# Layer norm, router, convolution kernel and choice of two experts in one stage: groups of tiles first, doublings second, choice last

**Profile.** The page is one execution under the profiler, slowest core; times in us unless marked ns, Lnnn a source line. Parts: engine busy times, 40 slices in busy tenths (PEclk is TensorE's granted clock), DMA queues, the critical chain, the costliest instruction groups (busy, mean ns, idle before and its releaser), DMA issues. The chain is left out here.

```text
span 1319.7 us, 27140 instructions
## 1 busy us (share of the span) xinstructions
PE 1151.9 (87%) x9434; PEld 826.9 (63%) x9434; DVE 895.3 (68%) x2749; ACT 674.5 (51%) x1087; POOL 746.1 (57%) x908
## 2 busy tenths in 40 slices
PE   0781499999999997999999996999769899999993
PEld 0560255555555554999999895777536576667773
DVE  7916788888888874666676662888874478863331
ACT  1661187777777774444444442555433255553330
POOL 2300478888888872455555552333328657626886
PEclk9895599999999998999999997999979999989997
DMA  9341400000000001222222222222339412254543
GB/s 315 141 162 39 172 22 26 25 27 27 27 26 26 27 26 38 62 67 72 72 69 69 65 71 68 64 64 60 118 86 279 129 38 61 77 208 68 76 53 30
DMA packets 90608, 104.04 MB, mean 79 GB/s; under 512 B 12876, under 2 KB 76044, under 8 KB 90380
## 3 DMA queue, kind: packets, MB, share of 16 engines
q1 hardware_dynamic: 69808, 75.13, 18.5%
q0 software_dynamic: 19968, 26.63, 8.6%
q10 hardware_dynamic: 732, 0.94, 0.2%
HBM read 55.52 MB, written 47.15 MB: 78 GB/s over the span
## 5 line engine op out<-in xcount | busy, mean ns | idle before, releaser
L842 ACT ACTIVATE probs<-ps 128x1024 f32<-128x1024 f32 x256 | 255.1, 1026 | 76.4 <-PE ps L752 76.4
L1050 POOL DMA_INDIRECT slots<-rowbuf,slots x192 | 194.5, 1013 | 65.8 <-issue 42.7
L1160 POOL DMA_INDIRECT y<-slot_y,where x144 | 150.9, 1048 | 142.0 <-DVE slot_y L1141 118.4
L1221 ACT ACTIVATE slot_h<-ps,own 128x256 f32<-128x256 f32 x288 | 120.6, 471 | 150.1 <-PE ps L1192 148.6
L1204 PEld LDWEIGHTS ps<-own,slot_h 128*128 128x128 f32 x1152 | 139.7, 192 | 4.0 <-ACT slot_h L1221 0.4
L1192 PE MATMUL ps<-slot_x,own 128*128 128x256 f32 x576 | 139.5, 385 | 2.2 <-DVE slot_x L1130 2.0
L1204 PE MATMUL ps<-own,slot_h 128*128 128x128 f32 x1152 | 140.2, 275 | 0.0
L768 PE MATMUL ps<-probs,vext 128*32 128x256 f32 x2048 | 136.9, 385 | 0.0
L1192 PEld LDWEIGHTS ps<-slot_x,own 128*128 128x128 f32 x576 | 104.5, 191 | 18.0 <-DVE slot_x L1130 6.6
L1637 POOL DMA_INDIRECT out<-xT,where x64 | 99.2, 1549 | 25.8 <-issue 18.3
L752 PE MATMUL ps<-q_stackT,k_stackT 32*128 32x256 f16 x1024 | 88.0, 275 | 0.5 <-ACT probs L842 0.2
(11 more groups left out here) (303 smaller groups left out, 2368.1 us busy)
## 6 DMA issues: line engine op xcount, KB each, us to landing
toeplitz<-conv_kernel SPq DMA_DIRECT2D x16, 1024.0 KB, 7.7
slots<-blank SPq DMA_DIRECT2D x26, 528.0 KB, 7.4
slot_rows<-slots SPq DMA_DIRECT2D x72, 132.0 KB, 2.2
routed<-y SPq DMA_DIRECT2D x32, 256.0 KB, 3.2
packs<-in_experts SPq DMA_DIRECT2D x1, 4624.0 KB, 14.4
packs<-in_experts SPq DMA_DIRECT2D x8, 578.0 KB, 7.0
xT<-slots SPq DMA_DIRECT2D x16, 264.0 KB, 2.8
out<-stream SPq DMA_DIRECT2D x16, 256.0 KB, 2.3
```

Source lines behind the costliest of these rows:

```text
L842: act.activation(probs[:, p % 4, :, :, :].rearrange("p j k t -> p j (k t)"), ps[:, 2 * (p % 2):2 * (p % 2) + 2, :], ACT.Exp, scale=DK ** - ...
L1050: return pool.indirect_dma_start(m["slot_dram"][layer], bass.IndirectOffsetOnAxis(ap=where, axis=0), m["rowbuf"][:, tile, :], None)
L1160: pool.indirect_dma_start(m["y_dram"][layer], bass.IndirectOffsetOnAxis(ap=where[:, j, h:h + 1], axis=0), y[:, j, h, :], None).then_inc(se ...
L1221: ins = act.activation(hidden[:, j % 2, k, :], ps[:, 2 * (j % 2) + k // 2, (k % 2) * LOT:(k % 2) * LOT + LOT], act_func, bias=own[:, j, P_ ...
```

**Timings so far.**

| what | value |
|---|---|
| time, median of 3 (lowest to highest) | 1328.55 us (1324.22 to 1329.76) |
| the profiled execution | 1321.64 us, span 1319.7 us |
| busy over the span | PE 1151.9, DVE 895.3, ACT 674.5, POOL 746.1 us |
| 60 to 80 us: busy PE, DVE, ACT | 18.95, 11.57, 15.54 us |
| 80 to 100 us: busy PE, DVE, ACT | 15.10, 0.00, 12.62 us |
| 101 to 136 us: busy PE, DVE, ACT | 4.41, 23.44, 3.83 us |

**Reference program.**

```python
xn = _layernorm(x)
# attention: a gate of each sequence and head
h = gelu(xn @ Wg1.T + bg1)
gate = sigmoid((h @ Wg2.T + bg2).mean(axis=1)) * sigmoid(g)
# experts: the router and the choice of two of eight
logits = relu(xn @ Wr1 + br1) @ Wr2 + br2
tg, ti = top_k(softmax(logits), 2)
tg = softmax(tg / 2)
...
# second layer: the kernel of the convolution, from parameters alone
P = exp(dtA[:, :, None] * arange(256))
K = 2.0 * einsum('hn,hnl->hl', Ct, P).real
```

**Modification.** The two functions become one, `first`, with one block and no barrier between them. VectorE measures and normalises all 16 groups in a row, then does doublings 0 to 2, waits for all logits, does the first two steps of the choice, doubling 3, the rest of the choice, the gate, the places, and the weights last. TensorE and ScalarE do all groups first; then the gate, the eight transposes of the powers, the counts (TensorE), and the four products. SyncE issues all clearing stores first and then stores the convolution kernel. x comes in 8 loads in place of 4. The gate's weights are loaded by ScalarE's queue at the start. `place`, `before` and `reached` lie in the memory of the doublings' buffer `cross`.

```diff
-        head(nc, a, m, out)
+        first(nc, a, m, out)
...
-        top2(nc, a, m)
...
-    LOADS = 4
-    FIRST = 4
+    LOADS = 8
+    COUNTS = (1, 2)
...
             for i, k in BLANK_CHUNKS:
-                if (i, k) == (1, 0):
-                    store_kernel(sp)
...
+            store_kernel(sp)
             sp.wait_ge(m["kernel_stored"], 16 * (1 + 8))
...
+            act.dma_start(wg2[:, :], a["wg2"]).then_inc(sem["rows_loaded"], 16)
+            act.dma_start(gb[:, :], a["gate_bias"]).then_inc(sem["rows_loaded"], 16)
...
             for g in range(GROUPS + 1):
                 if g < GROUPS:
                     take_xT(g)
-                if FIRST <= g < FIRST + 4:
-                    take_pair(2 * (g - FIRST))
-                    take_pair(2 * (g - FIRST) + 1)
-                if FIRST + 4 <= g < FIRST + 4 + ROUNDS:
-                    take_product(g - FIRST - 4)
                 if g >= 1:
                     activate(g - 1)
-            act.wait_ge(sem["rows_loaded"], 16)
+            act.wait_ge(sem["rows_loaded"], 48)
+            act.wait_ge(sem["gate"], 1)
+            act.activation(m["gate"][:, :], ps[:, 0, 0:B], ACT.Sigmoid, bias=gb[:, 0:1], scale=1.0 / T)
+            act.activation(gs[:, :], gb[:, 1:2], ACT.Sigmoid).then_inc(sem["gated"], 1)
+            act.wait_ge(sem["routed"], 1)
+            act.activation(z[:, :, :], z[:, :, :], ACT.Exp).then_inc(sem["weighed"], 1)
+            for q in range(QUADS):
+                take_pair(q)
+            act.wait_ge(sem["routed"], 2)
+            act.activation(v[2][:, :], v[2][:, :], ACT.Exp, scale=0.5).then_inc(sem["weighed"], 1)
+            for r in range(ROUNDS):
+                take_product(r)
...
             coefficients()
             measure(0)
             begin_powers()
-            measure(1)
-            normalise(0)
-            for i in range(3):
-                double(i)
-            measure(2)
-            normalise(1)
-            double(3)
-            dve.engine_nop().then_inc(sem["pair"], 1)
-            for g in range(3, GROUPS):
+            for g in range(1, GROUPS):
                 measure(g)
                 normalise(g - 1)
             normalise(GROUPS - 1)
+            for i in range(3):
+                double(i)
+            dve.wait_ge(sem["logits"], GROUPS)
+            choose_first()
+            double(3)
+            dve.engine_nop().then_inc(sem["pair"], 1)
+            choose_two()
+            dve.wait_ge(sem["gated"], 1)
+            c.did(ts(m["gate"][:, :], m["gate"][:, :], gs[:, :], None, ALU.mult))
+            place_two()
+            weigh_two()
...
-                if FIRST <= g < FIRST + 4:
-                    turn_pair(2 * (g - FIRST))
-                    turn_pair(2 * (g - FIRST) + 1)
-                if FIRST + 4 <= g < FIRST + 4 + ROUNDS:
-                    multiply(g - FIRST - 4)
                 if 1 <= g <= GROUPS:
                     make_hidden(g - 1)
                 if g >= 2:
                     make_logits(g - 2)
+            pe.wait_ge(sem["rows_loaded"], 48)
+            pe.wait_ge(sem["xT_ready"], GROUPS)
+            pe.wait_ge(sem["gelu_done"], GROUPS)
+            pe.matmul(ps[:, 0, 0:B], wg2[:, :], m["hsum"][:, :], start=True, stop=True).then_inc(sem["gate"], 1)
+            for q in range(QUADS):
+                turn_pair(q)
+            count(pe, m, sem, chosen, ones, COUNTS)
+            for r in range(ROUNDS):
+                multiply(r)
```

More of the change, by code:

```diff
@@ L190, in build, with first @@
             middle(nc, a, m, out)
-def head(nc, a, m, out):
+def first(nc, a, m, out):
     ps, cst, stream, xT, ident = m["ps"], m["cst"], m["stream"], m["xT"], m["ident"]
@@ L231, in head @@
         junk = sb("junk", [HG, 4, T])
+        z = sb("z", [P, TILES, E])
+        mask1, mask2 = sb("mask1", [P, TILES, E]), sb("mask2", [P, TILES, E])
+        v = [sb(f"v{i}", [P, TILES]) for i in range(5)]
+        wg2 = sb("wg2", [HG, P])
+        gb = sb("gb", [P, 2])
+        gs = sb("gs", [P, 1])
+        ones = sb("ones2", [P, P])
+        chosen = sb("chosen", [P, TILES, E])
+        lots = sb("lots", [P, 4, E])
+        n = TILES * E
+        spare = cross[:, :, :, :, :].rearrange("p a b c n -> p (a b c n)")
+        place = spare[:, 0:n].rearrange("p (t e) -> p t e", e=E)
+        before = spare[:, n:2 * n].rearrange("p (e t) -> p e t", e=E)
+        reached = spare[:, 2 * n:2 * n + LOTS[0] * E].rearrange("p (l e) -> p l e", e=E)
+        jrev = cst[:, C_JREV:C_JREV + E].unsqueeze(1).broadcast_to([P, TILES, E])
+        logits = ps[:, 4, :].rearrange("p (t e) -> p t e", e=E)
         zero, blank, xn = m["zero"], m["blank"], m["xn"]
@@ L236, in head @@
                 "ones", "power", "moments", "rstd", "xn_ready", "turned", "xT_ready", "hidden_ready", "relu_ready",
-                "gelu_done", "logits") + tuple(f"x{i}" for i in range(LOADS))))
+                "gelu_done", "logits", "routed", "weighed", "gate", "gated", "mask", "counts") + tuple(f"x{i}" for i in range(LOADS))))
         are, aim, cre, cim = (s4[:, NS * i:NS * (i + 1)] for i in range(4))
@@ L452, in normalise, with choose_first, choose_two @@
                 ins.then_inc(sem["xn_ready"], 1)
+            def choose_first():
+                c.link(dve.tensor_reduce(v[0][:, :], logits, AX.X, ALU.max))
+                tt(z[:, :, :], logits, wide(v[0][:, :]), ALU.subtract).then_inc(sem["routed"], 1)
+            def choose_two():
+                dve.wait_ge(sem["weighed"], 1)
+                c.link(dve.tensor_reduce(v[1][:, :], z[:, :, :], AX.X, ALU.add))
+                c.link(dve.reciprocal(v[1][:, :], v[1][:, :]))
+                c.link(tt(z[:, :, :], z[:, :, :], wide(v[1][:, :]), ALU.mult))
+                first_of(c, dve, mask1, z, v[0], v[4], jrev)
+                c.did(ts(m["rowbuf"][:, :, ROW_E1], v[4][:, :], -1.0, float(E), ALU.mult, ALU.add))
+                c.link(stt(z[:, :, :], mask1[:, :, :], -2.0, z[:, :, :], ALU.mult, ALU.add))
+                first_of(c, dve, mask2, z, v[1], v[4], jrev)
+                tt(chosen[:, :, :], mask1[:, :, :], mask2[:, :, :], ALU.add).then_inc(sem["mask"], 1)
+                tt(v[2][:, :], v[1][:, :], v[0][:, :], ALU.subtract).then_inc(sem["routed"], 1)
+                token = cst[:, C_TOKEN:C_TOKEN + TILES]
+                c.did(ts(m["rowbuf"][:, :, ROW_ID], token, float(TOKENS), None, ALU.add))
@@ new lines, in place_two @@
+            def place_two():
+                dve.wait_ge(sem["counts"], 1)
+                places(c, dve, ps, ones, before, place, lots[:, 0, :], COUNTS)
+                size, end, start, tmp = (lots[:, k, :] for k in range(4))
+                c.link(ts(tmp, size, 1.0 / LOT, 0.5 - 0.5 / LOT, ALU.mult, ALU.add))
+                c.link(ts(tmp, tmp, 1.5 * 2.0 ** 23, None, ALU.add))
+                c.link(ts(tmp, tmp, -1.5 * 2.0 ** 23, None, ALU.add))
+                c.link(dve.tensor_tensor_scan(end, ones[:, 0:E], tmp, 0.0, ALU.mult, ALU.add))
+                c.link(tt(start, end, tmp, ALU.subtract))
+                c.link(stt(place[:, :, :], start.unsqueeze(1).broadcast_to([P, TILES, E]),
+                           float(LOT), place[:, :, :], ALU.mult, ALU.add))
+                for choice, mask in enumerate((mask1, mask2)):
+                    c.link(tt(z[:, :, :], mask[:, :, :], place[:, :, :], ALU.mult))
+                    c.link(dve.tensor_reduce(v[4][:, :], z[:, :, :], AX.X, ALU.add))
+                    c.link(dve.tensor_copy(m["slots"][:, choice, :], v[4][:, :]))
+                n = LOTS[0]
+                c.link(tt(reached[:, :, :], cst[:, C_COUNT:C_COUNT + n].unsqueeze(2).broadcast_to([P, n, E]),
+                          end.unsqueeze(1).broadcast_to([P, n, E]), ALU.is_ge))
+                c.link(dve.tensor_reduce(m["table"][:, :], reached[:, :, :], AX.X, ALU.add))
+                c.link(ts(m["table"][:, :], m["table"][:, :], float(E - 1), None, ALU.min))
+                c.did(dve.tensor_copy(m["table_int"][:, :], m["table"][:, :]))
@@ new lines, in weigh_two @@
+            def weigh_two():
+                dve.wait_ge(sem["weighed"], 2)
+                c.link(ts(v[3][:, :], v[2][:, :], 1.0, None, ALU.add))
+                c.link(dve.reciprocal(v[3][:, :], v[3][:, :]))
+                c.link(tt(v[2][:, :], v[2][:, :], v[3][:, :], ALU.mult))
+                c.did(tt(m["rowbuf"][:, :, ROW_DW], v[3][:, :], v[2][:, :], ALU.subtract))
+                c.did(dve.tensor_copy(m["rowbuf"][:, :, ROW_W2], v[2][:, :]))
+            wide = lambda t: t.unsqueeze(2).broadcast_to([P, TILES, E])
@@ L454, in _ @@
+            c.did(dve.memset(ones[:, :], 1.0))
             coefficients()
@@ L559, in softmax_parts @@
     c.link(dve.tensor_tensor(z[:, :, :], z[:, :, :], wide(total[:, :]), ALU.mult))
[L562 to L651, removed]
-            c.link(dve.tensor_reduce(m["table"][:, :], reached[:, :, :], AX.X, ALU.add))
-            c.link(ts(m["table"][:, :], m["table"][:, :], float(E - 1), None, ALU.min))
```

(1 more changed line is left out.)

**Estimate beforehand.** Before attention, two stages run in turn, each bound by one engine while the others idle. Merging ends the stage at 104 us against 135.1, 31 us less: 1328.5 - 31 = 1297 us, between 1290 and 1306.

**After the run.** The kernel now needs 2.7% less time.

The changed kernel takes 1287.84 us (median of 10; 1287.36 to 1293.29) against 1326.0 us (median of 10; 1319.89 to 1329.76). The ratio of the means (1289.30 to 1325.55 us) is 0.9727, interval 0.9704 to 0.9749: 36.2 us less, between 33.3 and 39.2; the medians differ by 38.2 us. The profiled execution took 1289.53 us, span 1287.8 us. All ratios here are of executions in the chip's faster state; one of the four of the kernel with early doublings, at 1330.15 us, was in the slower one and is left out.

A forecast was written before the change was run, and what follows sets the result against it.

The forecast's parts named there:

- The main cause: Seam between the two stages: merging removes at most VectorE's 35.42 us wait, so VectorE ends at 99 to 101 us.
- No new waits on VectorE for the logits: Before the choice: logits at 65 us, VectorE through doublings 0 to 2 at 62 to 65, waiting 0 to 3 us.
- The step that failed: Merged stage's end: products near 87 us, then rounds and stores bring SyncE to 101 to 107 us; 104 taken against 135.1.
- The base: Whole kernel: starting time of 1328.5 us, from which the forecast subtracted 31 us.
- Nothing behind the barrier changes: From attention on: no later stage hides the saved time, so all 31 us should reach the end.
- the early start of group 0: Start of the groups: smaller first load shortens VectorE's 3.43 us wait, so VectorE ends some 2 to 3 us sooner.
- The way to the other side: Merged stage: TensorE at 1.2 GHz throughout, logits at 95 us, store at 138, about 1332 us; slower given 0.01.

The follow-up runs named there:

- the kernel with early doublings: Changed kernel with only VectorE's doublings put back between groups 0 to 3; ratio 0.9853 to the kernel before, 19.5 us faster.

**Why the prediction was right in its direction and mechanism, and too small in its size.**

The forecast was 1297 us, with 1290 to 1306 as the range; measured were 1287.84 us, a change of 36.2 us where 31 were forecast. The mechanism held: the idle time of VectorE between the stages went. Two sizes were off, the end of the merged stage and the time of the kernel before; together they do not explain the whole miss of 9.2 us, as the sum below shows.

**The main cause, as forecast.** VectorE's work in the two old stages is one sum of 86.2 us. Before, it ran in two parts with 35.42 us of idle time between; after, its work is 86.1 us, the longest wait within it is 3.5 us (for the counts), and attention's first load is issued at 100.84 us in place of 135.80. A second pair of traces gave 99.52 and 136.55, with 36.9 us of idle time before. That idle time had three pieces, and the trace of the kernel before shows them: VectorE ended its groups at 72.0 us, and ScalarE its last one at 94.4.

```profile
92.51 6.41 SPq L269 DMA_DIRECT2D out<-blank  x4
...
94.17 0.19 ACT L338 ACTIVATION_READ_ACCUMULATOR junk<-ps,b_router 64x1 f32 x1
100.20 0.58 SPq L587 DMA_DIRECT2D wg<-in_wg  x1
100.83 1.37 SPq L588 DMA_DIRECT2D gb<-in_gate_bias  x1
105.00 0.63 PE L593 MATMUL ps<-hsum,wg 64*128 64x32 f32 x2 [9.90 <-DMA gb<-in_gate_bias]
105.72 1.28 ACT L601 ACT_TABLE_LOAD   x1 [11.36 <-PE ps L593]
```

22.4 us went to TensorE's and ScalarE's arrears (72.0 to 94.4), 5.8 us to SyncE's last clearing stores and the barrier (to 100.20), and 7.2 us to the late loads of the gate's weights, the gate and its table of functions (to 107.43).

**It takes both halves of the change.** With the stages merged but the old order kept, the kernel was 7.6 us faster: VectorE then waited 25.7 us for the logits. With the new order but two stages it was 6.1 us faster: VectorE then stood idle for 30.5 us between the stages. Both together gave 36.2 us. Attention's start moved by 8.8 us, by 5.9 us and by 36.0 us (from the mean of 136.2 us), so that 21 us come only when the arrears are gone and the choice can follow at once. Within the merged stage, taking the transposes and products out from between the groups moved attention's start from 127.34 to 111.13 us, and taking out the doublings moved it on to 100.84 us. Not run alone was the early load of the gate's weights, a part of the merge.

**No new waits on VectorE for the logits.** The forecast allowed 0 to 3 us and counted on logits at 65 us. They came at 61.1 us, 1.7 us before VectorE had done the doublings in front of the choice. TensorE began at 18.1 us, where 19 was assumed, and only its first router pair ran at the slower level (1.91 us, the next one 1.02), where two slow iterations of 4.56 us were assumed. ScalarE's steps were 3.50 us once, then 2.21 us, and from 40 us on 2.43 us, the step read from the kernel before. VectorE ended at 97.9 us, where 99 to 101 were forecast.

**The step that failed: the end of the stage.** It was put at 104 us, from a range of 101 to 107: products from 87 us, four rounds of 2 us or longer at 1.2 GHz, 3.8 us of store issues and 2 us to land. By the trace the products began at 85.6 us, the fourth round was copied 9.1 us later (94.7), where 11.2 had been taken, the issues ended at 98.50 us, and the stores landed 1.7 us behind their issues, at about 100.2 us. The stage thus ended 3.8 us earlier than forecast and ahead of the whole range. Most of it, 2.1 us, is the rounds: only the first ran for the most part at the slower level, and the rest at the faster one:

```profile
87.30 0.63 PE L569 MATMUL ps<-pairT 128*128 128x128 f32 x2
87.73 0.55 PE L570 MATMUL ps<-dcol,pick 128*128 128x128 f32 x2
88.12 0.39 PE L569 MATMUL ps<-pairT 128*128 128x128 f32 x2
88.34 0.39 PE L570 MATMUL ps<-dcol,pick 128*128 128x128 f32 x2
```

ScalarE's copies of the four rounds then began at 88.76, 90.55, 92.34 and 94.12 us, 1.79 us apart. TensorE had been idle from 61.6 to 71.3 us (granted clock 0.50), had transposed until 79.5 and been idle until 82.0; from there it worked without a gap on counts and products, at 0.50, until the clock rose at 88.1 us. In the second trace of this kernel it rose near 85.4 us and in the one with four loads near 86.9 us, and the store's issues began at 93.42 and 94.01 us against 94.73. The two levels, 1.2 and 2.4 GHz, are those that the Trainium skill names in "TensorE: Matmul & The Clock Gate", Part 1: The HAM clock gate.

**The base.** The forecast subtracted from 1328.55 us, the median of three executions; over ten it was 1326.0 us. That is 2.5 us of the miss. The range was laid around the saving alone and left this out; its lower end, 38.5 us below the base, would have been 1287.5 us from 1326.0, and the measured 1287.84 us would have been just inside.

**"Nothing behind the barrier changes": not so.** In eight traces the part from attention's first load to the end took 1184.6 us on the mean with two stages and 1187.2 us with one, without overlap. The start moved by 36.0 us on the mean, and some 33.4 us should be left at the end. The two traced pairs differ by 32.1 and 33.5 us in time; the measured 36.2 us (33.3 to 39.2) holds 33.4 us at its edge. Some 1.1 us of the loss are in attention, where TensorE's last matmuls took 1.22 us in place of 0.71 at a lower granted clock. Some 2.4 us are in the first layer's experts, where TensorE waited 4.3 to 5.4 us for VectorE in place of 1.9 to 2.0, and the later stages give 0.9 us back. What lies behind either, and whether untraced executions lose this too, stays open.

**What the sum leaves open.** From the mean of 1325.55 us, 36.0 us less at the start and 2.6 us lost behind it give 1292.2 us; the mean measured is 1289.30 us. The 2.9 us between them are about as large as the uncertainty of the change, and no run explains them.

**What the forecast gave a wrong reason for.** It took the early start of group 0 from the smaller first load. With four loads again, group 0 began at 10.94 us, with no wait for x, and attention at 100.07 us. In the kernel after it is VectorE's chain of coefficients that ends just ahead of group 0. That x was there earlier even in four loads fits with ScalarE's queue issuing the 512 KB of rows later (4.02 against 2.69 us), but this was not isolated.

**The way to the other side** was TensorE at 1.2 GHz throughout, with logits at 95 us. It did not come: from the second one on the router's matmul pairs took 1.02 to 1.10 us, against 1.91 for the first, and the iterations kept pace with VectorE.

**What to carry to other kernels.**

Where one engine's work lies in two stages with idle time between, the idle time at the seam is the ceiling of a merge, here 35.4 us (the start of group 0, 2 us earlier, came on top of it). All idle time of the two stages would be too much: VectorE was idle for 49.8 of 136 us, and 14.9 us of that, at the start and in waits within, remained. The ceiling is reached only if the other engines' results are there when that engine wants them, so that side work must move out from between the units on which they depend, and into the place where the engine would wait; here the merge alone gave 8 us, the order alone 6, both 36. Side work that now ends the stage (here a store behind the last product) has to be priced at the clock that its engine will have there, here 0.63 against 0.39 us for a pair of product matmuls.

**What the runs showed of the hardware that was not expected.**

- TensorE, idle from 61.6 to 71.3 us and again from 79.5 to 82.0, ran the counts and the first products at the slower level and went on without a gap; its pairs of product matmuls went from 0.63 to 0.39 us at 88.1 us. In two other traces with the same work the change came near 85.4 and 86.9 us, so that one program gives stage ends 1.3 us apart (attention's start at 100.84 and 99.52 us).
- Each change of ScalarE's functions costs 1.28 us in the trace (at 105.72 us before). The Trainium skill has about 1283 ns for the load in "ScalarE: Activation LUTs", What ACT_TABLE_LOAD costs, and the trace agrees. Two of these loads are free behind doublings 2 and 3. With no doubling in front of the choice, VectorE waited 2.7 us, which holds the second load's end and the exponential.
- Attention took 384.53 to 384.55 us in three traces of kernels with two stages and 385.38 to 385.92 us in five with one, by the same instructions. The granted clock shows where: it rose later near the start (0.65 to 0.78 against 0.82 to 0.85 in the same 6 us) and fell before the last matmuls (1.22 against 0.71 us for four). What moved it was not isolated.
